# Moving the down product of five row tiles out of PSUM by ScalarE and GpSimd instead of VectorE

### What is the reference?

```
x = x + softmax(layernorm(x) @ ctx.T) @ ctx
z = layernorm(x)
h = silu(q4(z) @ q4(w_gate).T) * (q4(z) @ q4(w_up).T)     # 256 -> 704
x = x + q4(h) @ q4(w_down).T                              # 704 -> 256
```

### What does the change do?

For tiles 0 to 4 `add_down` becomes two steps: ACT copies the product from PSUM to a new SBUF buffer `ffn_rows[n]` with the row factor as its scale, and POOL adds that to x1. `down(n+1)` then waits for ACT's copy. For tiles 5 to 7 nothing is changed.

```diff
+    ROWS_ON_POOL = 5
+        ffn_rows = [sb(f"ffn_rows{n}", [P, D]) for n in range(ROWS_ON_POOL)]
...
+            def add_down(n):                      # POOL
+                pool.wait_ge(down_saved, n + 1)
+                rows = x1[n // PAIR][:, n % PAIR, :]
+                pool.tensor_tensor(rows, rows, ffn_rows[n][:], ALU.add).then_inc(rows_ready[n], 1)
...
             h_over_scale(5)
+            add_down(0)
             scale_times_exponent(4)
...
             out_factor(3)
+            add_down(1)
             scale_times_exponent(5)
...
             h_over_scale(7)
+            add_down(2)
             out_factor(4)
+            add_down(3)
             out_factor(5)
             out_factor(6)
+            add_down(4)
             out_factor(7)
...
+            def save_down(n):                     # ACT
+                act.wait_ge(down_ready, n + 1)
+                act.wait_ge(h_out_ready, n + 1)
+                act.activation(ffn_rows[n][:], down_view(n), ACT.Copy, scale=h_out[:, n:n + 1]).then_inc(down_saved, 1)
...
             silu_of_gate(5, 1)
+            save_down(0)
             silu_of_gate(6, 0)
...
             h_magnitude(5)
+            save_down(1)
             silu_of_gate(7, 0)
...
             save_hT(3, 1)
+            save_down(2)
             save_hT(4, 0)
             h_magnitude(6)
             save_hT(4, 1)
             save_hT(5, 0)
             h_magnitude(7)
+            save_down(3)
+            save_down(4)
             save_hT(5, 1)
...
             h_inverse(4)                          # DVE
-            add_down(0)
             h_row_top(4)
...
             h_times_scale(3, 0)
-            add_down(1)
             h_scale_low(3)
...
             h_exponent(4)
-            add_down(2)
             h_block_max(7)
...
             h_times_scale(5, 1)
-            add_down(3)
             h_round_up(6)
             h_round_back(6)
             h_times_scale(6, 0)
-            add_down(4)
             h_exponent(5)
...
                 if n == 0:                        # PE, down(n)
                     pe.wait_ge(zT_saved, PAIRS)
+                elif n <= ROWS_ON_POOL:
+                    pe.wait_ge(down_saved, n)
                 else:
                     pe.wait_ge(rows_ready[n - 1], 1)
```

More of the change, by code:

```diff
@@ L208, in xattn_fp4_ffn_kernel @@
         h_hi_ready, h_lo_ready, hT_ready, hT_saved = sem("h_hi_ready"), sem("h_lo_ready"), sem("hT_ready"), sem("hT_saved")
-        down_ready = sem("down_ready")
+        down_ready, down_saved = sem("down_ready"), sem("down_saved")
         block = stack.enter_context(nc.Block())
```

### Where does the old version spend its time?

One profiled execution on the slowest core, in us unless ns is written; L12 is line 12 of the kernel. 1 busy time (PEld: TensorE's weight loads), 2 busy tenths in 40 slices (PEclk: granted clock), 3 DMA queues, 4 the chain that ended last, 5 costly groups with the idle time before them and its releaser, 6 DMA issues.

```text
span 108.2 us, 1809 instructions; the slowest of 8 cores (106.1 to 108.2 us)
## 1 busy us (share of the span) xinstructions
PE 85.2 (79%) x552; PEld 56.1 (52%) x552; DVE 90.4 (84%) x229; ACT 67.1 (62%) x143; POOL 42.8 (40%) x69
## 2 busy tenths in 40 slices
PE   0054469639989979979797969799999997799980
PEld 0053349326867953434545444448656477576650
DVE  0435699999999999559999999999999999798901
ACT  4007499579899889345779756967266172754230
POOL 6053249647870510640360493930165705710000
PEclk9999999999999999999999999999999999999999
DMA  3799995000000000000000000000000200020211
GB/s 84 176 304 294 281 330 202 0 0 3 3 0 0 0 6 0 0 0 0 0 0 0 6 3 3 0 0 6 0 0 0 97 0 0 6 97 0 97 48 48
DMA packets 2968, 5.67 MB, mean 52 GB/s; under 512 B 336, under 2 KB 720, under 8 KB 2960
## 3 DMA queue, kind: packets, MB, share of 16 engines
q1 hardware_dynamic: 2960, 5.57, 16.6%
HBM read 4.52 MB, written 1.05 MB: 51 GB/s over the span
## 4 chain that ended last, share of the span: by engine, by line
PE 63%; DVE 14%; ACT 8%; issue 6%; DMA 5%; SPq 1%; DVEq 0%; ACTq 0%
PE gu_ps L1343 23%; PE down_ps L1366 10%; PE down_ps L1369 6%; PE mag_ps L1260 6%; PE mag_ps L1241 5%; DMA ctxT<-ctxT_dram 5%; PE hT_ps L1295 4%; PE hT_ps L1354 3%; DVE h L919 3%; PE gu_ps L1229 2%; ACT hT L597 2%; ACT silu L581 2%; DVE x L995 1%; PE mag_ps L1251 1%; PE down_ps L1324 1%
## 5 line engine op out<-in xcount | busy, mean ns | idle before, releaser
L1343 PE MATMUL gu_ps<-wgu,zT 128*128 128x512 f16 (+1 forms) x144 | 32.5, 381 | 3.7 <-DVE h L919 2.8
L1343 PEld LDWEIGHTS gu_ps<-wgu,zT 128*128 128x128 f16 x144 | 14.0, 101 | 19.7 <-issue 5.1
L406 POOL TENSOR_TENSOR h<-h,h_inv 128x704 f32<-128x704 f32 x7 | 11.0, 1565 | 20.4 <-DVE h_inv L933 20.4
L1366 PE MATMUL down_ps<-wd,hT 128*128 128x256 f16 x88 | 16.7, 274 | 1.2 <-DVE x L995 0.8
L597 ACT ACTIVATE hT<-hT_ps 128x640 f16<-128x640 f16 (+1 forms) x16 | 11.5, 754 | 6.4 <-PE hT_ps L1354 6.1
L581 ACT ACTIVATE silu<-gu_ps,gu_exp 128x256 f32<-128x256 f32 (+1 forms) x16 | 8.6, 554 | 10.1 <-PE gu_ps L1343 10.0
L393 POOL TENSOR_TENSOR w_v<-w_v,w_inv 128x1024 f32<-128x1024 f32 (+2 forms) x5 | 9.9, 1980 | 6.7 <-DVE w_inv L764 6.7
L1369 PE MATMUL down_ps<-wd,hT 128*128 128x256 f16 (+1 forms) x48 | 11.4, 274 | 0.0
L741 DVE TENSOR_REDUCE w_scale<-w_v 128x32 f32<-128x512 f32 (+3 forms) x6 | 5.5, 913 | 6.8 <-DMA w_v<-w_gu_dram 6.8
L387 POOL TENSOR_TENSOR ln_rstd<-ln_vareps,minus_half 128x2 f32<-128x2 f32 x8 | 5.9, 740 | 11.2 <-DVE ln_vareps L729 11.2
L1366 PEld LDWEIGHTS down_ps<-wd,hT 128*128 128x128 f16 x88 | 7.9, 98 | 3.7 <-DVE x L995 1.8
(11 more groups left out here) (117 smaller groups left out, 175.2 us busy)
## 6 DMA issues: line engine op xcount, KB each, us to landing
x_in<-x_dram SPq DMA_DIRECT2D x4, 256.0 KB, 9.2
xT_in<-xT_dram SPq DMA_DIRECT2D x4, 256.0 KB, 9.6
out_dram<-x SPq DMA_DIRECT2D x3, 256.0 KB, 2.2
w_v<-w_dn_dram SPq DMA_DIRECT2D x2, 352.0 KB, 9.2
w_v<-w_gu_dram SPq DMA_DIRECT2D x2, 256.0 KB, 3.3
w_v<-w_gu_dram SPq DMA_DIRECT2D x1, 512.0 KB, 6.6
w_v<-w_gu_dram SPq DMA_DIRECT2D x1, 384.0 KB, 7.9
out_dram<-x SPq DMA_DIRECT2D x2, 128.0 KB, 1.9
```

The costliest lines, as they stand in the source:

```text
L406: pool.tensor_tensor(v, v, over_h_blocks(h_inv[:, n]), ALU.mult).then_inc(h_v_ready[n], 1)
L1343: last = pe.matmul(gu_ps[:, a * P:b * P], zT[q][:, t, zh, c, :], wgu[:, wh, c, a * P:b * P], start=(i == 0), stop=(i == len(steps) - 1))
L1366: last = pe.matmul(down_view(n), hT[n % 2][:, ch, :], wd[:, ch, :], start=(ch == 0), stop=(ch == HC - 1))
```

### How long did it take before?

| what | value |
|---|---|
| time, median of 3 runs | 110.48 us (109.73 to 111.24) |
| span of the profiled execution | 108.2 us |
| PE busy | 85.2 us (79%) |
| DVE busy | 90.4 us (84%) |
| ACT busy | 67.1 us (62%) |
| POOL busy | 42.8 us (40%) |
| `add_down` on DVE (L995) | 8 times, 482 ns each |
| granted TensorE clock | 1.00 on all cores |

### What did the forecast say?

PE was taken as the limit, full from 76 to 90 us, then its list and holes set the end. Plus 1.3 us (tile 3's copy) and 0.15 (tile 2's) made plus 1.45; predicted 111.9 us, range 110.5 to 113.4.

### Faster or slower?

Slower: a run takes 2.8% more time than it did.

The changed kernel takes 113.91 us, the median of five executions, against 110.10 us for the kernel before in five of its own; the ratio is 1.0284 (95% interval 1.0241 to 1.0327), some 3.1 us. One of the five, of 119.82 us, had cores 0 to 3 at a lower granted clock than the others (0.88 to 0.91) and is left out of the ratio; the other four took 113.25 to 114.08 us. The kernel is slower, and 113.91 us lies beyond the upper end of the range that was given, 113.4.

A forecast was written before the change was run, and what follows sets the result against it.

The forecast's parts named there:

- the kernel would become slower: Whole kernel: 111.9 us predicted; chances 0.30 slower by over 2%, 0.66 within 2%, 0.04 faster by over 2%.
- DVE's relief would bring PE nothing: From 76 to 90 us: PE is busy all 14.00 us, DVE 13.63, so relieving DVE gives PE nothing to win.
- the copy of tile 3 would wait for save_hT(5,0) and h_magnitude(7): Between down(3) and down(4): bank free about 1.85 us after down(3) ends instead of 0.56, plus 1.3 us.
- the rounding of tile 6: On DVE, releasing h_magnitude(7): expected to end near 94.3 us, in time; if not, up to 1 us more lost.
- the copy of tile 2 would hold save_hT(4,0) back by 0.15 us: In ACT's list, ahead of save_hT(4,0), which started at 90.30 us before the change: set back by 0.15 us.
- the copies of tiles 0 and 1 would cost nothing: On ACT: these two copies fall into its idle time; no cost in the sum.
- That of tile 4: On ACT: the copy of tile 4 falls beside the transposes on PE; no cost in the sum.
- Sum: plus 1.45 us: After 90 us: plus 1.3 us for the late copy of tile 3 and 0.15 for that of tile 2.
- The way to the other side: Before 90 us, other cores or runs: PE waits for DVE; five adds give back up to 2.4 us, for 109.5.

### Why the loss was twice what was forecast

The main cause of the measured 3.1 us: ACT frees the one PSUM bank of the down product late, for one tile. Its copy of tile 3's product stands in ACT's list behind save_hT(5,0), which copies transposes of tile 5, and h_magnitude(7), which makes the magnitudes of tile 7, so PE stands still for 2.05 us between down(3) and down(4) instead of 0.58, and about the end of that wait the granted clock of TensorE halves on most cores, so that down(4) takes 3.62 to 3.82 us instead of 2.24. With this copy moved ahead of those two steps, and all else as changed, the kernel took 110.48 us (ratio to before 1.0009, 0.998 to 1.0038). With the wait left as it was and 12 unread matmuls put into it, it took 112.37 us beside 113.64 unaltered, and the clock stayed up through down(4) on all cores.

- That the kernel would become slower, and that DVE's relief would bring PE nothing: this held, though a loss of over 2%, which came, had been given a chance of 0.30 only. On the slowest core PE is busy 14.00 of the 14.00 us from 76 to 90, before and after. DVE is relieved of five adds and waits 5.02 us for PE later on.
- That the copy of tile 3 would wait for save_hT(5,0) and h_magnitude(7), each 0.70 to 0.76 us: this held. The forecast put the bank free 1.85 us after down(3), 1.3 later than before; measured were a hole of 2.05 us and 1.46.
- That the rounding of tile 6, which h_magnitude(7) waits for, would come in time: this held. It ended at 94.67 us, and h_magnitude(7) started at 94.77 behind save_hT(5,0), which ended at 94.72.
- That the copy of tile 2 would hold save_hT(4,0) back by 0.15 us: 0.09 was measured. That the copies of tiles 0 and 1 would cost nothing: with tiles 0 to 2 alone moved the kernel took 110.47 us (ratio 0.9984, 0.995 to 1.0017). That of tile 4, forecast to cost nothing, did so: with it on ACT and the copy of tile 3 in time the stretch from the end of down(3) to the end of down(7) took 11.81 to 11.83 us, against 11.84 or 11.85 before.
- The step that failed was the end of the sum, "Sum: plus 1.45 us". It counted the hole as time lost once, with the work behind it as long as before. The terms that it had measured 1.46 + 0.09 = 1.55 us. The term that it lacked is the clock: five of the eight cores went on at half clock, the slowest of them for 3.4 us, which cost them 1.4 to 1.6 us more. On the three cores where it did not fall the forecast sum is right, but the time is that of the slowest core.
- The way to the other side, PE waiting for DVE before 90 us on other cores, could give nothing back. In the kernel before, DVE's first add starts at 75.9 to 78.0 us. PE does wait for DVE earlier, last for 1.13 us at 62 to 65 us, but no add stands ahead of that. From 70 to 90 us it waits for DVE on none of the eight cores: its only wait that the trace shows there is one of 0.6 or 0.8 us, for ACT's copies of the transposes. With the copy in its right place all five adds are off DVE, and the kernel took 110.48 us beside 110.57 of the kernel before: nothing gained.

That the idle time of PE brings the clock down, and not the work that ACT and POOL were given, is shown from both sides. The kernel before, with only DVE's add of tile 3 moved behind three steps of its own list, had a hole of 2.22 to 2.25 us, the clock down in down(4) on seven cores, and took 113.43 us. And the changed kernel kept its clock when PE was kept busy: with 12 or 16 unread matmuls in the wait, down(4) took 2.23 or 2.24 us on all 16 cores of the two profiled executions. The granted clock had only the two values 1.00 and 0.50 in stretches that lie wholly at one level. The Trainium skill, "TensorE: Matmul & The Clock Gate", section "What's actually happening", has the same two, full and 4/8, and says that the gate follows how busy PE has been. The traces agree with both: matmuls of 256 columns start 0.11 us apart at one level and 0.21 at the other, and keeping PE busy kept the clock. The same page, section "Loop structure matters more than you think", has DVE copying a result out of PSUM as something that "doesn't break PE warmth". It has the next matmuls "follow immediately". For the 0.58 us wait of the kernel before that holds. A copy that let PE wait for 2.05 us (by ACT) or 2.22 to 2.25 (by DVE) did break it: that the wait is only for a copy out of PSUM is no protection.

Left open: why the clock fell on five cores and not on the three others, with a hole of the same length and the same work around it. Nor do the runs say at what length between 1.13 us, the longest wait of PE at full clock in the kernel before, and 2.05 us a hole begins to cost the clock.

### What carries over to other kernels?

Before a read of a single PSUM bank is moved to another engine, look at what stands ahead of it in that engine's list at that moment: the next product waits for all of it, whatever the engines' busy shares say. Price a hole of 2 us in TensorE's work twice, once as its length and once more as the work behind it at half clock (1.46 and 1.4 to 1.6 us here), and remember that the slowest of eight cores is likely to be one that pays both. Waits of up to 1.13 us brought no fall on any profiled core here. Taking work off an engine that is 97% busy (13.63 of 14.00 us) brings nothing where TensorE is at 100%.

### What did the runs show of the hardware?

A hole of 2.05 us in a stream of matmuls that had been at full clock came with half clock on five of eight cores, in both profiled executions of the changed kernel; one of 2.2 us on seven of eight. Over more executions it is the same: in the eight of the changed kernel that its two ratios (1.0284 and 1.0252) rest on, 5 to 7 cores have a mean clock of 0.984 or 0.985, and the slowest core is one of them each time. With 12 matmuls in the hole no core of four executions is below 0.996, with 16 one of 32 is (0.980).

The clock fell 1.8 to 2.7 us after the last matmul of down(3), which on some cores is behind the hole and on some still in it. On core 2 of the changed kernel it was low from 96.1 to 99.6 us, from 0.17 us behind the start of down(4). On core 7 of the kernel in which DVE made the hole PE stands still from 93.62 to 95.85 us, and the clock is low before it starts again:

```profile
93.70:95.40 1.70, 0.00 (x0) 0.00 (x0) 1.63 (x4) 1.18 (x2) 0.94 (x2) 1.00 0.00 0
95.60:95.80 0.20, 0.00 (x0) 0.00 (x0) 0.19 (x1) 0.09 (x1) 0.00 (x0) 0.50 0.00 0
```

The kernel before has PE idle for 0.92 to 0.94, for 1.13 and for 0.80 us between 56 and 71 us, and for 0.58 before down(4), at full clock and without a fall on any of its eight profiled cores. In three of 24 other executions of it a single core has a mean clock of 0.984, never the slowest; no trace shows where it fell there. The fall is not in proportion to the idle time, it is all or nothing by core, so two cores with the same instructions take 13.3 or 14.8 us over the same stretch.

A granted clock of 1.00 in a row, or over a whole core, is to be held against the matmuls. On core 4 of the kernel before the matmuls of 512 columns start 0.43 us apart from 40.5 to 44.5 us and 0.22 apart from then on, while the rows say 1.00 throughout: the clock's record starts only at 44.5. The changed kernel's core 2 has the same up to 44.9 us, so this is no part of the difference.

A chain of waits can name the wrong engine: a step that waits for two semaphores is put down to the event that came last, even where that event raised a count that this step had no need of. The idle time in the engine's own timeline (0.05 us here between 94.02 and 95.92) settles it.
